# Turning twelve of sixteen blocks of weight rows by TensorE instead of by transposing DMA

**Profiler page.** One profiled execution on the slowest core, in us unless ns is written; L12 is line 12 of the kernel. 1 busy time (PEld: TensorE's weight loads), 2 busy tenths in 40 slices (PEclk: granted clock), 3 DMA queues, 4 the chain that ended last, 5 costly groups with the idle time before them and its releaser, 6 DMA issues.

```text
span 1485.4 us, 22655 instructions
## 1 busy us (share of the span) xinstructions
PE 1328.9 (89%) x9456; PEld 780.3 (53%) x9456; DVE 742.7 (50%) x857; ACT 525.3 (35%) x905; POOL 726.6 (49%) x539
## 2 busy tenths in 40 slices
PE   6339999999999999996748949999999999999998
PEld 5127777676666666656744414444444444444443
DVE  1942344544544444457757544545445555554421
ACT  5025565556656666555542111212101112211100
POOL 1000434444444444127535246868768877876600
PEclk9769999999999999998969979999999999999999
DMA  9887677777777877799998845222222222231120
GB/s 314 357 345 278 245 267 285 280 266 277 289 284 287 307 289 285 257 368 243 222 213 176 192 106 165 85 69 74 85 58 57 85 86 85 86 86 59 55 58 29
DMA packets 225398, 284.14 MB, mean 191 GB/s; under 512 B 145680, under 2 KB 145680, under 8 KB 211600
## 3 DMA queue, kind: packets, MB, share of 16 engines
q1 hardware_dynamic: 224144, 274.30, 57.2%
q10 hardware_dynamic: 1152, 8.39, 2.0%
HBM read 215.55 MB, written 33.55 MB: 168 GB/s over the span
## 4 chain that ended last, share of the span: by engine, by line
PE 62%; SPq 15%; DMA 12%; DVE 6%; ACT 2%; issue 2%; POOL 1%; DVEq 0%; POOLq 0%; ACTq 0%
PE pv L618 14%; PE pv L620 14%; PE bank L619 10%; SPq L340 9%; PE bank L514 8%; DMA klast<-ctx 5%; PE pv L609 4%; PE sums L564 3%; PE sums L619 3%; PE pv L514 2%; PE pv L586 2%; SPq L391 2%; DMA arena<-L_attn_Wq 1%; DMA arena<-L_ffn_weight_q 1%; SPq L390 1%
## 5 line engine op out<-in xcount | busy, mean ns | idle before, releaser
L618 PE MATMUL pv<-arena,turned 128*128 128x512 f16 x1024 | 390.2, 381 | 25.9 <-DMA arena<-prod 20.1
L620 PE MATMUL pv<-arena,turned 128*128 128x512 f16 x1024 | 390.0, 381 | 0.0
L619 PE MATMUL bank<-arena,turned 128*128 128x512 f16 x768 | 292.1, 380 | 0.0
L1148 POOL TENSOR_TENSOR prod<-prod,qkv 128x1024 f32<-128x1024 f32 x64 | 158.4, 2475 | 205.2 <-DVE den L930 205.2
L676 ACT COPY arena<-bank 128x512 f32<-128x512 f32 x382 | 197.5, 627 | 149.8 <-PE bank L514 149.3
L514 PE MATMUL bank<-ident,arena 128*128 128x128 f32 x1528 | 195.2, 283 | 53.5 <-DMA arena<-ctx 45.4
L514 PEld LDWEIGHTS bank<-ident,arena 128*128 128x128 f32 x1528 | 169.5, 143 | 79.6 <-DMA arena<-ctx 45.8
L705 ACT ACTIVATE prod<-prod 128x1024 f32<-128x1024 f32 x64 | 69.7, 1089 | 358.7 <-POOL prod L1141 358.7
L618 PEld LDWEIGHTS pv<-arena,turned 128*128 128x128 f16 x1024 | 100.6, 98 | 148.5 <-issue 22.8
L930 DVE TENSOR_REDUCE den<-prod 128x16 f32<-128x1024 f32 x64 | 77.4, 1209 | 195.0 <-ACT prod L705 194.4
L620 PEld LDWEIGHTS pv<-arena,turned 128*128 128x128 f16 x1024 | 100.6, 98 | 122.2 <-issue 2.5
(11 more groups left out here) (93 smaller groups left out, 1622.4 us busy)
## 6 DMA issues: line engine op xcount, KB each, us to landing
arena<-ctx SPq DMA_DIRECT2D x256, 512.0 KB, 10.8
x_buf<-x SPq DMA_DIRECT2D x16, 1024.0 KB, 4.8
arena<-L_attn_Wq SPq DMA_DIRECT2D x16, 1024.0 KB, 7.6
x_scratch<-x_buf SPq DMA_DIRECT2D x16, 1024.0 KB, 12.6
x_buf<-x_scratch SPq DMA_DIRECT2D x16, 1024.0 KB, 4.8
out<-x_buf SPq DMA_DIRECT2D x16, 1024.0 KB, 4.1
arena<-L_ffn_weight_q SPq DMA_DIRECT2D x8, 1024.0 KB, 6.7
arena<-x_scratch ACTq DMA_DIRECT2D x8, 1024.0 KB, 9.2
```

The lines of the kernel that those rows point to most:

```text
L618: nc.tensor.matmul(high, x_high[p][:, c, :], w_high[d][:, c, :], start=(c == 0), stop=False)
L619: nc.tensor.matmul(low, x_high[p][:, c, :], w_low[d][:, c, :], start=(c == 0), stop=(c == DC - 1))
L620: mm = nc.tensor.matmul(high, x_low[p][:, c, :], w_high[d][:, c, :], start=False, stop=(c == DC - 1))
L1148: nc.gpsimd.tensor_tensor(S, S, qkv[:, ORDER[m], 2 * DH:3 * DH].unsqueeze(1).broadcast_to((P, DS, DH)), ALU.mult).then_inc(weighted_ready, 1)
```

**Starting point.**

| what | before |
|---|---|
| time, median of 3 runs | 1484.16 us (1484.15 to 1489.61) |
| profiled execution: time, span | 1487.17 us, 1485.4 us |
| PE busy | 1328.9 us (89%) |
| DVE, POOL, ACT busy | 742.7 us, 726.6 us, 525.3 us |
| mean granted TensorE clock | 0.963 of full speed |

**Task.**

```python
x = x + xattn(layernorm(x), ctx_4096)            # softmax(x @ ctx.T) @ ctx, 64 batches of 32 queries
n = layernorm(x)
q, k, v = n @ Wq + bq, n @ Wk + bk, n @ Wv + bv   # k and v have one head; q enters summed over its heads
x = x + broadcast(softmax(q * k * 64**-0.5) @ v)
r = weight_ranges.astype(float32)                # one (min, max) for each group of 32 weights
w = weight_q3 / 7.0 * (r[:, 1:2] - r[:, 0:1]) + r[:, 0:1]
x = x + layernorm(x) @ w.reshape(2048, 2048).T + bias
```

**Patch.** Row blocks 0 to 11 are no longer split and turned by DMA. TensorE turns them, 16 float32 transposes of 128 x 128 in four PSUM banks for each row block, one row block behind each deferred projection and two more behind the last; ScalarE writes the high half and VectorE the low half from PSUM straight into `w_high` and `w_low`. Row blocks 12 to 15 keep the old way. The row blocks get other homes in memory, loads wait for other events, and the order of the first eight products changes: three column blocks of the first tile come ahead of the second tile's. The diff, cut to its core:

```diff
+BY_PE = 3 * TPB
+ROW_HOME = (0, 1, 0, 2, 3, 1, 0, 2, 3, 1, 0, 2, 0, 2, 0, 2)
+W_HOME = (0, 1, 3, 2)
 EARLY = tuple(range(6))
 LATER = tuple(t for t in range(NT) if t not in EARLY)
 ORDER = EARLY + LATER
 POS = {t: n for n, t in enumerate(ORDER)}
-BESIDE = ((0, 0), (0, 1), (1, 0), (1, 1), (0, 2), (1, 2), (0, 3), (1, 3))
+BESIDE = ((0, 0), (0, 1), (0, 2), (1, 0), (1, 1), (1, 2), (0, 3), (1, 3))
...
-    for t in LATER[2:]:
-        tokens("xn2", t)
+    for n in range(len(LATER)):
+        tokens("rows", n)
+        if n + 2 < len(LATER):
+            tokens("xn2", LATER[n + 2])
+    for n in range(len(LATER), BY_PE):
+        tokens("rows", n)
     return order
 
 
...
-        row_home = [x_buf[:, 1, :], arena[:, SLOTS * SLOT:SLOTS * SLOT + D],
-                    arena[:, SLOTS * SLOT + 2 * D:SLOTS * SLOT + 3 * D], xn[:]]
+        row_home = [x_buf[:, 1, :], turned[:, D:2 * D], xn[:], prod[:]]
 
         def natural(space):
             parts = space.bitcast(F16)
             return parts[:, 0:D], parts[:, D:2 * D]
 
-        row_parts = [natural(prod[:]), natural(arena[:, SLOTS * SLOT + D:SLOTS * SLOT + 2 * D]),
-                     natural(arena[:, SLOTS * SLOT + 3 * D:SLOTS * SLOT + 4 * D]), natural(wqkv[:, 0:D])]
-        token_parts = [row_parts[0], row_parts[3]]
+        row_parts = {0: natural(wqkv[:, 0:D]), 2: natural(prod[:])}
+        token_parts = [row_parts[2], row_parts[2]] + [row_parts[0]] * (NT - 2)
...
             def load_rows(t):
-                s = ROW_SLOT[t]
-                if row_use(t) > 1:
-                    wait_rows_split(sp, max(n for n in range(t) if ROW_SLOT[n] == s))
-                elif s == 0:
+                home, before = ROW_HOME[t], row_before(t)
+                if t == 0:
                     wait_x1_stored(sp, NT - 3)
                     sp.wait_ge(stats2_ready, NT - 2)
-                elif s == 3:
+                elif t == 1:
+                    sp.wait_ge(qkv_done, len(EARLY))
+                elif t == 3:
+                    wait_tokens_split(sp, 0)
+                elif t == 4:
+                    wait_tokens_turned(sp, 0)
+                elif t == 13:
                     wait_tokens_split(sp, 1)
+                elif before < BY_PE:
+                    wait_rows_turned(sp, before)
                 else:
-                    sp.wait_ge(group_scored, GROUPS * NT)
-                sp.dma_start(row_home[s].bitcast(I32), q_rows[t]).then_inc(rows_loaded[s], 16)
+                    wait_rows_split(sp, before)
+                sp.dma_start(row_home[home].bitcast(I32), q_rows[t]).then_inc(rows_loaded[home], 16)
 
             def turn_rows(t):
-                d, s = t // TPB, ROW_SLOT[t]
+                d, home = t // TPB, ROW_HOME[t]
                 part = slice((t % TPB) * P, (t % TPB + 1) * P)
-                if t == 0:
-                    sp.wait_ge(pv_filled, 4 * NT - 2)
-                elif t == 4:
-                    sp.wait_ge(pv_filled, 4 * NT)
-                elif t == 8:
+                if t == BY_PE:
                     sp.wait_ge(qkv_done, NT)
-                elif t == 12:
-                    wait_rows_turned(sp, 9)
-                    wait_rows_turned(sp, 10)
                 wait_rows_split(sp, t)
-                high, low = row_parts[s]
-                sp.dma_start_transpose(w_high[d][:, :, part], high).then_inc(w_turned[s], 16)
-                sp.dma_start_transpose(w_low[d][:, :, part], low).then_inc(w_turned[s], 16)
+                high, low = row_parts[home]
+                sp.dma_start_transpose(w_high[d][:, :, part], high).then_inc(w_turned[home], 16)
+                sp.dma_start_transpose(w_low[d][:, :, part], low).then_inc(w_turned[home], 16)
 
             def turn_tokens(i):
...
-            load_rows(2)
+            load_rows(1)
             load_rows(0)
-            load_rows(1)
             sp.wait_ge(pv_filled, 4 * NT)
             sp.dma_start(bias_row, bias.unsqueeze(0).broadcast_to((P, D))).then_inc(bias_loaded, 16)
             store_x1(NT - 1)
+            load_rows(2)
             load_rows(3)
-            turn_rows(0)
             turn_tokens(0)
             load_x1(1)
-            for t in range(1, 2 * TPB):
-                load_rows(t + 3)
-                turn_rows(t)
-            load_rows(11)
+            for t in range(4, BY_PE + 1):
+                load_rows(t)
             turn_tokens(1)
-            load_rows(12)
-            for t in range(2 * TPB, OT):
-                if 11 <= t < 14:
-                    load_rows(t + 2)
-                elif t == OT - 1:
-                    load_x1(2)
-                turn_rows(t)
+            load_rows(13)
+            turn_rows(12)
+            load_rows(14)
+            turn_rows(13)
+            load_rows(15)
+            turn_rows(14)
+            load_x1(2)
+            turn_rows(15)
...
+            def turn_rows(t):
+                pe.wait_ge(w_ready, t + 1)
+                source = row_home[ROW_HOME[t]]
+                turn_blocks([("rows", t, u) for u in range(4)],
+                            lambda name: [source[:, (4 * name[2] + j) * P:(4 * name[2] + j + 1) * P]
+                                          for j in range(4)])
+
+            def wait_last_turn(b):
+                n = LAST_IN[b]
+                pe.wait_ge(bank_split if TURNS[n][0] in SPLIT else bank_copied, EMPTIED[n])
+
             def product(p, d, k):
                 if k >= 4:
                     pe.wait_ge(y_emptied, k - 3)
+                else:
+                    if k < 3:
+                        wait_last_turn(NBANK + k)
+                    if k > 0:
+                        wait_last_turn(k - 1)
...
             def wait_block(d):
-                for t in range(TPB * d, TPB * (d + 1)):
-                    wait_rows_turned(pe, t)
+                if TPB * d < BY_PE:
+                    pe.wait_ge(bank_split, EMPTIED[TURN["rows", TPB * d + TPB - 1, 3]])
+                else:
+                    wait_rows_turned(pe, OT - 2)
+                    wait_rows_turned(pe, OT - 1)
 
...
@@ -656,8 +688,11 @@
                 project(t)
                 if n == 0:
                     pe.wait_ge(x1_ready, 4 * NT)
+                turn_rows(n)
                 if n + 2 < len(LATER):
                     turn_xn2(LATER[n + 2])
+            for n in range(len(LATER), BY_PE):
+                turn_rows(n)
             pe.wait_ge(qkv_read, NT)
             for k, (p, d) in enumerate(BESIDE):
...
             def rows_high(t):
+                d, part = t // TPB, slice((t % TPB) * P, (t % TPB + 1) * P)
+                if t < BY_PE:
+                    for u in range(4):
+                        n = TURN["rows", t, u]
+                        act.wait_ge(bank_full, n + 1)
+                        nc.scalar.activation(w_high[d][:, 4 * u:4 * u + 4, part],
+                                             bank[BANK_OF[n]][:].rearrange("p (j n) -> p j n", n=P), ACT.Copy,
+                                             scale=1.0 / LO).then_inc(w_high_made, 1)
+                    return
                 act.wait_ge(w_ready, t + 1)
-                s, use = ROW_SLOT[t], row_use(t)
-                if use > 1:
-                    act.wait_ge(w_turned[s], 32 * (use - 1))
-                elif s == 0:
-                    wait_tokens_turned(act, 0)
-                elif s == 3:
+                if t == 12:
+                    act.wait_ge(qkv_done, NT)
+                elif t == 13:
                     wait_tokens_turned(act, 1)
-                nc.scalar.activation(row_parts[s][0], row_home[s], ACT.Copy, scale=1.0 / LO).then_inc(w_high_made, 1)
+                else:
+                    wait_rows_turned(act, t - 2)
+                home = ROW_HOME[t]
+                nc.scalar.activation(row_parts[home][0], row_home[home], ACT.Copy,
+                                     scale=1.0 / LO).then_inc(w_high_made, 1)
...
+            normalise_later(2)
             normalise3(0)
-            rows_high(0)
             token_high(0)
-            find_least(3)
-            for n in range(2, len(LATER)):
-                normalise_later(n)
-                empty_later(n)
-                if n <= 8:
-                    rows_high(n - 1)
-                    find_least(n + 2)
-                if n == 8:
-                    normalise3(1)
-            rows_high(8)
-            find_least(11)
-            rows_high(9)
-            find_least(12)
+            for n in range(len(LATER)):
+                rows_high(n)
+                if n + 2 < len(LATER):
+                    empty_later(n + 2)
+                if n + 3 < len(LATER):
+                    normalise_later(n + 3)
+                find_least(n + 3)
+            rows_high(10)
+            find_least(13)
+            rows_high(11)
+            normalise3(1)
             token_high(1)
-            for t in range(10, OT):
+            find_least(14)
+            rows_high(12)
+            find_least(15)
+            for t in range(13, OT):
```

(114 more changed lines are left out.)

**Forecast.** Products fill the matmul engine once running, so the end follows their start plus one stall. Gains of 7 (start), 17 (stall) and 3 us (clock) sum to 27, giving 1457 us, range 1441 to 1477.

**Outcome.** Change in run time: -2.7%.

The changed kernel takes 1446.08 us (median of 4 runs, 1443.42 to 1449.15) against 1486.42 us (4 runs): a ratio of 0.9728, 95% interval 0.9697 to 0.9758. The forecast was 1457 us with a range of 1441 to 1477. The profiled execution after took 1445.92 us with a span of 1444.2 us, 41.2 us shorter than the 1485.4 us of before.

A forecast was written before the change was run, and what follows sets the result against it.

The forecast's parts named there:

- 36 us of removed waits: Deferred projections after attention: matmul engine's waits on the normalising activation (31.2 us) and last read-out (5.8 us) mostly go.
- 29 us of added transposes: Deferred stage: sixteen more transposes per row block on the matmul engine, 0.15 us each, 2.4 us per block, twelve blocks.
- the earlier start: End of the deferred stage: the products start near 784 us instead of 791, a gain of 7 us.
- TensorE at about 10 us per row block: Changed deferred stage: an iteration of 48 matmul-engine records becomes 64, near 10 us; GpSimd and VectorE should not pace it.
- The stall: Matmul engine's wait for the last turned row block, among the products: 20.1 us shrinks to 0 to 6, gaining 17.
- The clock term: Around the two long waits: about 5 us at the lower clock mostly disappear, a gain of 3 us.
- The other side: Deferred stage: four-engine chain through shared PSUM banks, 13.5 us per iteration, products near 820 us, time about 1492; slower 0.06.

**Why the prediction was right in direction and range, and short in size.**

The measured gain is 40.3 us (1486.42 to 1446.08); 27 were forecast, so 1457 us within 1441 to 1477, as three terms: 7 us from an earlier start of the products, 17 us from a shorter stall ahead of the last column block, 3 us from less time at the lower clock.

**Main cause.** The transposing DMAs of the weight rows paced the deferred stage. With these DMAs replaced by plain copies, and nothing else of the change, the stage from the end of attention to the first product went from 122.7 to 99.9 us; the changed kernel has 101.1. The shorter stage is 21.6 of the 41.2 us between the two profiled executions; the shorter stall, below, is 16.6. The copies alone took the kernel from 1485.45 to 1466.33 us, about half of the gain. The trace of before shows by what path: issuing the transposing DMAs of eight row blocks held SyncE's queue for 94.5 of 110 us, row loads stood behind them, ScalarE waited for homes to come free, and TensorE waited for ScalarE. Plain copies of the same blocks held the queue for 51.4 us and 16-byte copies for 9.6, at the same start, so below some 50 us the queue was no longer the limit. The forecast had this wait right: ScalarE in order behind row splits whose transposing DMAs are slow. Queue time and landing of the transposes were not changed apart from each other.

The Trainium skill says in "Advanced Engine Details and Errata", section "X-Bar Transpose (TRN2)", that transposing DMAs are as fast as regular ones. In median landing the trace agrees: 7.9 and 9.2 us before (from the two sources of the halves), 8.7 and 11.1 for plain copies in pieces of 256 bytes. The stage was 22.8 us longer all the same. What differs in the traces is the longer hold on the issuing queue and the slowest single landing, 24.8 us against 17.4; TensorE's longest wait, 20.0 us, stood behind that one.

**The step that was mis-sized** is the earlier start, 7 us forecast and 21.6 measured. It set 36 us of removed waits against 29 us of added transposes. The price of the transposes is the larger error: sixteen take 1.75 us, not the 2.4 that came from the mean of a mixed stretch, so twelve blocks cost 21.0 us, 8.0 less. The waits were sized nearly right: the forecast named two, 31.2 and 5.8 us, which add to 37.0 and not 36, and left out 8.0 more on the normalising activation and 2.8 at the start of the stage. So TensorE waited 47.8 us before; 9.4 remained after, and 38.4 went, 2.4 more than the 36. That gives 38.4 - 21.0 = 17.4 us. The remaining 4.2 us no run assigns. An estimate for the clock comes near: TensorE's busy time in each ten microseconds from 670 us to the first product, times the share of the clock that was not granted, adds up to 6.8 us before and 2.9 after. Before, the lowest slices are 0.57 and 0.50 of full speed from 740 to 760 us, the 1.2 GHz level for most of it, when TensorE had stood still for 20 us, but only 1.9 us of its work fall there; the 0.66 from 700 to 710 us, with 6.4 us of work, weighs more.

**TensorE at about 10 us per row block** was forecast for the changed stage; it is 8.74 us, and TensorE does set it: with the row transposes done twice it became 10.44 us and the kernel took 1464.44 us. With three quarters of them left out it was 8.41 us, and the kernel took 1452.46 us, as that run had a wait of 12.2 us of its own. By the steps, then, leaving out three quarters of the transposes that were put on TensorE would save about 4 us over twelve blocks: load, scaling, addition and split hold the stage near the same length.

**The stall** was forecast to fall from 20.1 to between 0 and 6 us, and fell to 3.5. The reason given was that the new order puts six products in front of the last column block, where the old one blocked the fifth and sixth, and that only four row blocks are left. The second half alone is right. Before, too, the stall stood at the seventh product and TensorE waited at neither the fifth nor the sixth. With the old order of the first eight products in the changed kernel the time is 1447.95 us and the stall 4.8 us, so the order does nothing, and the forecast came true by half of its reason. What counts is when the load of row block 13 can go out: 13.6 us after the first product instead of 31.2. When it was held back to 31.6 us in the changed kernel, the stall returned to 21.9 us and the time to 1466.60 us. The chain from this load to the issue of the last block's DMA kept its length (43.7 us before, 46.0 after). In the changed kernel blocks 0 to 11 are finished when the products start, and the load waits only for the second token tile's split. Before, it waited for the split of block 11, and this for block 8, in the same home, to be turned by DMA: the split ended 28.5 us after the first product.

**The clock term**: 2.8 us are left when 0.2 of attention, 21.6 and 16.6 are taken from 41.2 (1.8 of them in the first six products, 1.0 behind the stall); 3 were forecast. If the clock also gave the 4.2 us of the stage, it gave more than twice the forecast, so the nearness of 2.8 to 3 is in part luck. From 870 to 880 us, in and behind the long stall, the granted clock of before was 0.50 of full speed; after, the slice with the short stall has 0.83. No run changed the clock alone.

**The other side**, 13.5 us per row block through a chain of four engines, did not come: with the splits of twelve blocks through shared PSUM banks TensorE waited 3.2 us for VectorE's read-outs in the stage (2.6 and 0.6).

**What to carry to other kernels.**

Read a DMA's cost in the queue that issues it as well as in its landing: a transposing DMA that holds the queue for up to 14.6 us delays every load behind it, and engines that work in order pass the delay on. Moving such work to the busiest engine can still pay if that engine was waiting for it: 21 us of added TensorE work took the place of 38 us of waits. When a last block arrives late, follow its chain back to the load that begins it and ask what that load waits for; in this kernel holding that load back cost 20 us, and the order of the consumers moved nothing.

**What the runs showed of the hardware.**

GpSimd's addition of the minimum (line 1208 after), 5580 ns on `x_buf` before, takes 3641 ns in the changed stage on the same shape (groups by line, 668 to 770 us). There it runs while VectorE reads PSUM for the low halves; before, it ran while VectorE split with two operands in SBUF:

```profile
L1208 POOL TENSOR_TENSOR x_buf<-x_buf,probs 128x2048 f32<-128x2048 f32 x4 | 14.6, 3641 | 12.6 <-DVE x_buf L1007 12.5
...
L1003 DVE SCALAR_TENSOR_TENSOR probs<-wqkv 128x64 f32<-128x64 f16 x12 | 6.7, 560 | 0.0
```

Each kernel has both kinds: in the changed one the two additions that run beside splits from SBUF, at 790.92 and 804.18 us, take 5.56 us, and in the kernel before the one at 811.75 us, with no VectorE operation on two SBUF operands beside it, takes 3.64. VectorE's small operation that forms maximum less minimum of each weight group (line 1003, 128 x 64) fell from a mean of 2401 ns (11 of them, 668 to 792 us) to 560. The Trainium skill, "SBUF — State Buffer", section "SBUF: two separate sides", describes a pair of ports that VectorE operations with two SBUF inputs and GpSimd operations take exclusively, the loser waiting for the whole instruction; both numbers agree with that. Taking the splits' input from PSUM thus made two operations shorter that the change does not touch.
